# Half 0's attention moved a tile later in a macaron block, values placed straight from PSUM, one closing sum on VectorE

## The chip, the cores and the metric

One Trainium2 chip, all 8 cores, each with one sequence of 512 tokens and no traffic between them. The metric is the device time of the slowest core in microseconds. Before: median 148.79 of 3 runs (148.75 to 164.47).

## What is computed

For x of shape (8, 512, 128) in float32:

```python
x = x + 0.5 * ffn(layernorm(x))       # 8 experts, top 2 by softmax
x = x + attention(layernorm(x))       # linear attention, 8 heads of 16
x = x + 0.5 * ffn(layernorm(x))       # the same weights again

def ffn(x):
    probs = softmax(x @ gate_w.T + gate_b)
    gate = top-2 probabilities of each token, 0 elsewhere
    h = relu(x @ w1[e] + b1[e])       # 128 -> 512, every expert e
    return sum_e gate[:, e] * (h @ w2[e] + b2[e])

def attention(x):
    q, k, v = from rms_norm(x, gamma) @ w_q, w_kv
    phi(u) = [1, u, u_i * u_j / sqrt(2)]        # second Taylor expansion
    out = phi(q / 4) @ (phi(k)^T v) / max(phi(q / 4) . sum phi(k), 1e-5)
    return out @ w_out
```

## The kernel before

All experts run on all tokens. A core's 512 tokens are two halves of 256 (two tiles, or chunks, of 128 each). Each float32 product is three matmuls of rounded parts (high x high, high x low, low x high; `three`, L768 to L770): ACT rounds (`round_h`, L594), VectorE subtracts to get the low part (`split_h`, L1136).

The work of both layers is a list of 26 blocks, `ORDER` (13 a layer, in 32 units a layer), a block being one expert over one half or over both. The written order is by unit u, the same on every engine: TensorE does the first matmuls of unit u (`mm1`), what `misc(f, u)` names, then the second matmuls of unit u - 3 (`mm2`, LAG = 3). ACT rounds unit u, VectorE splits it. When a block's second matmuls are done, VectorE multiplies by the gate (`gate_y`, L1160) into `gy`, and GpSimd adds that to `acc` (`add_gated`, L524). The last block of each half (`CLOSING`) isn't added there: `transpose_sum` (L830, L834) turns `acc` and `gy` back to token order by matmuls with the identity into one PSUM tile (bank M or Q), and VectorE adds half of it to `x` (`add_ffn`, L1272).

In the first layer half 0 closes at unit 28, so its attention part starts inside the layer: `statistics` and `normed` on VectorE (`xa`, L1195) with a power on GpSimd between them (`inverse_deviation`, L470), `transpose_xn` at u = 30 into M, `round_xT` and `split_xT` to `nTh` and `nTl`, and `keys_values(0)` at u = 32 into banks Q and M. ACT copies each tile's 456 columns (keys, sums, values) to `kv` (`copy_kv`, L672, L675), then places the values in `vp` (`place_kv`, L680) and two more pieces in `phk` (L681, L682). VectorE (`key_features`, L1288 to L1291) and GpSimd (`key_pairs`, L552) build the products of keys in `phk`. Half 1 follows behind the layer: its keys and values are made from the raw residual (`transpose_raw`), with the deviation applied by ACT's copy. Query forms (`query_forms`, with ACT's `square`, L688) fill TensorE between these steps. `sum_keys` (L977) waits for features, pairs and values of a tile.

Behind the attention comes the second layer's normalisation: `statistics`, the power on GpSimd, `normed` for two tiles on VectorE, `transpose_xn` (L850), and the second layer. Ahead of everything TensorE runs 11 filler matmuls (`keep_busy`, L1087) and then `project_weights(0)` (L900, L906), whose result ACT rounds to the first weight. SP issues the loads and the two stores in a fixed order; the first weight is loaded from ACT's queue.

Of the kernel before, what the change touches and what calls it, by code (L numbers as in the profile page):

```python
# [182 lines left out]
def macaron(nc, x_d, gamma_d, wq_d, wkv_d, wo_d, gw_d, gb_d, w1_d, b1_d, w2_d, b2_d, out_d):  # L183
    with ExitStack() as ctx:
# [54 lines left out]
        kv = sb("kv", [P, TC, KVW])  # L239
# [3 lines left out]
        values = kv[:, :, C_V:KVW].rearrange("p c (h e) -> p c h e", h=HEADS)  # L243
# [55 lines left out]
        mhalf_ready, filler_ready = sem("mhalf_ready"), sem("filler_ready")  # L299
        bias4_ready, bias_ready, own_ready = sem("bias4_ready"), sem("bias_ready"), sem("own_ready")  # L300
# [289 lines left out]
        def _(act):  # L590
# [22 lines left out]

            def exps(r):
                act.wait_ge(shifted, r + 1)
                act.activation(ex[:, route_chunks(r), :], lg[:, route_chunks(r), :], ACT.Exp).then_inc(exp_done, 1)
# [52 lines left out]
            def copy_kv(g, c):  # L669
                act.wait_ge(kv_full, g * HC + c + 1)  # L670
                if g == 0:
                    act.activation(kv[:, c, :], KV_c[c], ACT.Copy).then_inc(kv_copied, 1)  # L672
                else:
                    act.wait_ge(rstd_ready, LN_ATTN + 2)
                    act.activation(kv[:, HC + c, :], KV_c[c], ACT.Copy, scale=rstd[:, HC + c:HC + c + 1]).then_inc(kv_copied, 1)  # L675

            def place_kv(t):

                act.wait_ge(kv_copied, t + 1)
                act.activation(vp[:, t, :, 0:DH], values[:, t, :, :], ACT.Copy)  # L680
# [18 lines left out]
            def ffn(f):  # L699
                for u in range(UNITS + LAG + 1):  # L700
# [9 lines left out]
                    if f == FFN1:  # L710
# [12 lines left out]
                        if u == 30:  # L723
                            round_xT(LN_ATTN)
                        if u in (32, 33):
                            copy_kv(0, u - 32)
                            place_kv(u - 32)
# [22 lines left out]
            square(0, 2)  # L750
            copy_kv(1, 0)
            copy_kv(1, 1)
            place_kv(HC)
# [5 lines left out]
            for p in range(QCH // 2 - 1):  # L759
                square(1, p)  # L760
            round_xT(LN2)
# [4 lines left out]
        def _(pe):  # L766
# [48 lines left out]
            def transpose_sum(i):  # L815


# [3 lines left out]
                elif i == 1:  # L821
                    pe.wait_ge(kv_copied, HC)
                elif i == NH:
                    pe.wait_ge(gT_plain, len(ROUTES))
                else:
                    pe.wait_ge(row_ready, len(PAIRS))
                out = sum_of(i)
                pe.wait_ge(acc_done, adds_before(q))
                for c in range(HC):
                    pe.matmul(out[:, c, :], acc[:, (i % NH * HC + c) * P:(i % NH * HC + c + 1) * P], ident[:, :],  # L830
                              start=(c == 0), stop=False)
                pe.wait_ge(gy_done, q + 1)
                for c in range(HC):
# [653 lines left out]
```

## Time and profile before

| What | Value |
|---|---|
| Median of 3 runs | 148.79 us |
| Profiled execution | 148.6 us, span of its slowest core 146.9 us |
| Spans of the 8 cores | 145.7 to 146.9 us |
| Granted TensorE clock, 8 cores | 0.998 to 1.000 |
| TensorE busy | 138.9 us, 95% |
| VectorE busy | 98.5 us, 67% |
| ScalarE busy | 69.7 us, 47% |
| GpSimd busy | 47.9 us, 33% |

The page and all views are of core 5, the slowest, unless another core is named; times in them count from the start of its span. An engine's busy time is what its instructions cover, waits excluded. A timeline row gives an instruction's start, its length, the engine, the line, what it writes and reads, and in brackets how long the engine was idle before it and whose work ended that. VectorE's instructions overlap by up to 0.1 us, TensorE's by more, so a start says more than an end. Fp32 matmuls that are not of rounded parts appear as two records each.

### The profile page before, as it was taken

What the parts mean: (1) busy time and instruction counts of PE and PEld (TensorE: products, weight loads), DVE (VectorE), ACT (ScalarE), POOL (GpSimd) and SP (SyncE); (2) the same over time, 40 slices, a digit from 0 to 9 for tenths busy, and PEclk for the clock granted to TensorE, in tenths of its full rate; (3) what the DMA queues carried; (4) which work ended last, traced back from release to release, by engine and by line L of the source; (5) the groups of instructions that cost most, each with busy time, mean ns of one, the idle gap of its engine ahead of it and who ended that gap; (6) DMA issues with size and microseconds to landing.
All of it is one profiled execution on the core that took longest, in us unless ns stands there. A gap on an engine that the chain in (4) does not pass through costs nothing.

```text
span 146.9 us, 2886 instructions; the slowest of 8 cores (145.7 to 146.9 us)
## 1 busy us (share of the span) xinstructions
PE 138.9 (95%) x1052; PEld 119.3 (81%) x1052; DVE 98.5 (67%) x253; ACT 69.7 (47%) x140; POOL 47.9 (33%) x73
## 2 busy tenths in 40 slices
PE   6999999999999999699979989999799999999992
PEld 6787977777789999698847578689699998888992
DVE  2648896575876766944594754997689747566562
ACT  3037658776754753344755044363343544344410
POOL 7406223346296393316750010000322024032030
PEclk9999999999999999999999999999999999999999
DMA  3669995184012442110000000001100037400602
GB/s 115 56 201 211 252 289 185 36 180 34 4 40 11 36 63 51 25 36 0 0 4 0 4 0 0 7 2 26 46 4 0 2 72 129 91 15 21 36 0 71
DMA packets 10119, 8.65 MB, mean 59 GB/s; under 512 B 1458, under 2 KB 8306, under 8 KB 10106
## 3 DMA queue, kind: packets, MB, share of 16 engines
q1 hardware_dynamic: 9962, 8.22, 27.3%
q10 hardware_dynamic: 144, 0.26, 0.6%
q8 instruction: 8, 0.13, 0.4%
q14 instruction: 5, 0.04, 0.1%
HBM read 8.16 MB, written 0.29 MB: 58 GB/s over the span
## 4 chain that ended last, share of the span: by engine, by line
PE 74%; issue 12%; DVE 8%; POOL 2%; ACT 2%; DVEq 0%; POOLq 0%; ACTq 0%
PE z L789 6%; PE z L794 6%; PE z L790 6%; PE y L770 6%; PE y L769 6%; PE y L768 6%; PE N L768 3%; PE y L1087 3%; PE N L770 3%; PE N L769 3%; PE DEN L794 3%; PE DEN L789 3%; PE DEN L790 3%; PE Q L900 3%; POOL rstd L470 2%
## 5 line engine op out<-in xcount | busy, mean ns | idle before, releaser
L594 ACT ACTIVATE hh<-z 128x512 fp32r<-128x512 f32 x46 | 27.5, 598 | 34.7 <-PE z L794 34.4
L1136 DVE SCALAR_TENSOR_TENSOR hl<-z,hh 128x512 fp32r<-128x512 f32 x46 | 31.6, 688 | 18.0 <-ACT hh L594 17.5
L524 POOL TENSOR_TENSOR acc<-acc,gy 128x256 f32<-128x256 f32 (+1 forms) x18 | 16.7, 930 | 42.7 <-DVE gy L1160 42.7
L768 PE MATMUL y<-hh,w2h 128*128 128x256 f32 (+1 forms) x72 | 24.3, 337 | 0.0
L789 PE MATMUL z<-xTh,w1h 128*128 128x256 f32 (+1 forms) x76 | 22.4, 313 | 0.3 <-DVE w1l L1267 0.3
L769 PE MATMUL y<-hl,w2h 128*128 128x256 f32 (+1 forms) x72 | 21.9, 304 | 0.0
L770 PE MATMUL y<-hh,w2l 128*128 128x256 f32 (+1 forms) x72 | 21.9, 304 | 0.0
L790 PE MATMUL z<-xTh,w1l 128*128 128x256 f32 (+1 forms) x76 | 21.6, 303 | 0.0
L794 PE MATMUL z<-xTl,w1h 128*128 128x256 f32 (+1 forms) x76 | 18.1, 303 | 0.0
L1136 DVE SCALAR_TENSOR_TENSOR hl<-DEN,hh 128x512 fp32r<-128x512 f32 x18 | 12.4, 690 | 7.8 <-ACT hh L594 7.6
L594 ACT ACTIVATE hh<-DEN 128x512 fp32r<-128x512 f32 x18 | 10.8, 598 | 11.5 <-PE DEN L794 11.3
L789 PEld LDWEIGHTS z<-xTh,w1h 128*128 128x128 f32 x76 | 14.3, 188 | 1.9 <-issue 0.6
L516 POOL TENSOR_TENSOR w2l<-stage,w2h 128x512 fp32r<-128x512 f32 x8 | 10.3, 1293 | 16.4 <-ACT w2h L640 16.4
L470 POOL TENSOR_TENSOR rstd<-var,mhalf 128x2 f32<-128x2 f32 x6 | 4.4, 726 | 32.7 <-DVE var L1186 28.3
L768 PEld LDWEIGHTS y<-hh,w2h 128*128 128x128 f32 x72 | 13.5, 188 | 1.8 <-issue 0.7
L769 PEld LDWEIGHTS y<-hl,w2h 128*128 128x128 f32 x72 | 13.6, 189 | 1.7 <-issue 1.2
L790 PEld LDWEIGHTS z<-xTh,w1l 128*128 128x128 f32 x76 | 14.3, 189 | 0.7
L770 PEld LDWEIGHTS y<-hh,w2l 128*128 128x128 f32 x72 | 13.5, 188 | 0.7
L794 PEld LDWEIGHTS z<-xTl,w1h 128*128 128x128 f32 x76 | 12.1, 189 | 0.7
L768 PE MATMUL N<-hh,w2h 128*128 128x256 f32 (+1 forms) x32 | 10.8, 336 | 0.0
L769 PE MATMUL N<-hl,w2h 128*128 128x256 f32 (+1 forms) x32 | 9.8, 307 | 0.0
L770 PE MATMUL N<-hh,w2l 128*128 128x256 f32 (+1 forms) x32 | 9.8, 307 | 0.0
(226 smaller groups left out, 283.9 us busy)
## 6 DMA issues: line engine op xcount, KB each, us to landing
stage<-in_w SPq DMA_DIRECT2D x15, 256.0 KB, 6.2
gate<-gates_dr SPq DMA_DIRECT2D x14, 128.0 KB, 4.6
gate<-gates_dr SPq DMA_DIRECT2D x6, 256.0 KB, 5.6
stage<-in_w ACTq DMA_DIRECT2D x1, 256.0 KB, 3.5
x<-in_x SPq DMA_DIRECT2D x2, 128.0 KB, 3.6
out<-x SPq DMA_DIRECT2D x2, 128.0 KB, 1.7
phq<-in_wkv SPq DMA_DIRECT2D x1, 128.0 KB, 6.2
phq<-in_wq SPq DMA_DIRECT2D x1, 64.0 KB, 6.6
```

The costliest lines, as they stand in the source:

```text
L470: pool.tensor_tensor(rstd[:, chunks(o % NH)], var[:, chunks(o % NH)], mhalf[:, :], ALU.pow).then_inc(rstd_ready, 1)
L516: pool.tensor_tensor(part_lo[n][rows], stage[rows, n, :], part_hi[n][rows].bitcast(F32), ALU.subtract).then_inc(w_lo[n], 1)
L524: pool.tensor_tensor(acc[:, tokens(q)], acc[:, tokens(q)], gy[:, q % 2, 0:width(q)], ALU.add).then_inc(acc_done, 1)
L594: act.activation(hh[:, v % RING, :], z_of(v), ACT.Relu).then_inc(h_hi, 1)
L768: pe.matmul(out, a_hi, b_hi, start=start, stop=False)
L769: pe.matmul(out, a_hi, b_lo, start=False, stop=False)
L770: return pe.matmul(out, a_lo, b_hi, start=False, stop=stop)
L789: pe.matmul(out[:, cc * w:(cc + 1) * w], w1h[:, e, col], x_hi, start=(cc == 0), stop=False)
L790: pe.matmul(out[:, cc * w:(cc + 1) * w], w1l[:, e, col], x_hi, start=False, stop=False)
L794: mm = pe.matmul(out[:, cc * w:(cc + 1) * w], w1h[:, e, col], x_lo, start=False, stop=(cc == len(cols) - 1))
L900: mm = pe.matmul(projected(e), less_last[:, :], stage[:, 2 * e, :], start=True, stop=(e >= COLUMN_EXPERTS))
L1136: dve.scalar_tensor_tensor(hl[:, v % RING, :], z_of(v), 0.0, hh[:, v % RING, :].bitcast(F32), ALU.max, ALU.subtract).then_inc(h_lo, 1)
```

## The change

- `kv` holds 328 columns instead of 456. The values are placed into `vp` by ACT straight from PSUM, and what reuses the banks waits for `v_copied` where it waited for `kv_copied`.
- Half 0's attention steps stand one unit later in the written order (transposes, rounding, split, keys and values, copies, key features of tile 0).
- `transpose_sum` is split in `transpose_acc` and `transpose_last`. For half 0 of both layers VectorE adds `acc` to `gy` first (`sum_done`), and only that sum is transposed. At the end half 1's `acc` is transposed first.
- Half 1's keys and values come ahead of query form 2, ACT's copies of them ahead of the square of that form, and the variance ahead of the raw split on VectorE.
- The second layer's first normalisation subtracts the mean while GpSimd computes the power; then VectorE scales tile 0 and ACT tile 1.
- 8 fillers instead of 11.

```diff
@@ -236,11 +236,10 @@
-        kv = sb("kv", [P, TC, KVW])
+        kv = sb("kv", [P, TC, C_V])
-        values = kv[:, :, C_V:KVW].rearrange("p c (h e) -> p c h e", h=HEADS)
@@ -611,6 +611,12 @@
+            def scale_second(o):
+                t = o % NH * HC + 1
+                act.wait_ge(x_centred, 1)
+                act.wait_ge(rstd_ready, o + 1)
+                act.activation(xn[:, t, 0:D - 1], xn[:, t, 0:D - 1], ACT.Copy, scale=rstd[:, t:t + 1]).then_inc(second_scaled, 1)
...
             def exps(r):
@@ -668,16 +674,16 @@
                 act.wait_ge(kv_full, g * HC + c + 1)
-                if g == 0:
-                    act.activation(kv[:, c, :], KV_c[c], ACT.Copy).then_inc(kv_copied, 1)
-                else:
+                if g > 0:
                     act.wait_ge(rstd_ready, LN_ATTN + 2)
-                    act.activation(kv[:, HC + c, :], KV_c[c], ACT.Copy, scale=rstd[:, HC + c:HC + c + 1]).then_inc(kv_copied, 1)
+                act.activation(kv[:, g * HC + c, :], KV_c[c][:, 0:C_V], ACT.Copy,
+                               scale=rstd[:, HC + c:HC + c + 1] if g > 0 else 1.0).then_inc(kv_copied, 1)
...
+                values = KV_c[t % HC][:, C_V:KVW].rearrange("p (h e) -> p h e", h=HEADS)
+                act.activation(vp[:, t, :, 0:DH], values, ACT.Copy, scale=rstd[:, t:t + 1] if t >= HC else 1.0)
                 act.wait_ge(kv_copied, t + 1)
-                act.activation(vp[:, t, :, 0:DH], values[:, t, :, :], ACT.Copy)
                 act.activation(phk[:, t, :, FA + FB_LIN:FA + FB_ONE], kw[:, t, :, 0:DH], ACT.Copy)
@@ -720,11 +726,11 @@
                             round_weights(ROUND_UNITS.index(u))
-                        if u == 30:
+                        if u == 31:
                             round_xT(LN_ATTN)
-                        if u in (32, 33):
-                            copy_kv(0, u - 32)
-                            place_kv(u - 32)
+                        if u in (33, 34):
+                            copy_kv(0, u - 33)
+                            place_kv(u - 33)
                     else:
@@ -747,9 +753,9 @@
             square(0, 1)
-            square(0, 2)
             copy_kv(1, 0)
             copy_kv(1, 1)
+            square(0, 2)
             place_kv(HC)
@@ -758,6 +764,7 @@
                 square(1, p)
+            scale_second(LN2)
             round_xT(LN2)
@@ -812,27 +819,32 @@
-            def transpose_sum(i):
...
+            def transpose_acc(i):
...
+                q = CLOSING[i]
+                if i == 1:
+                    pe.wait_ge(v_copied, HC)
+                else:
+                    pe.wait_ge(row_ready, len(PAIRS))
+                pe.wait_ge(acc_done, adds_before(q))
+                for c in range(HC):
+                    pe.matmul(sum_of(i)[:, c, :], acc[:, (HC + c) * P:(HC + c + 1) * P], ident[:, :],
+                              start=(c == 0), stop=False)
...
+            def transpose_last(i):
...
                     pe.wait_ge(wkv_ready, 1)
-                elif i == 1:
-                    pe.wait_ge(kv_copied, HC)
                 elif i == NH:
                     pe.wait_ge(gT_plain, len(ROUTES))
+                if i % NH == 0:
+                    pe.wait_ge(sum_done, i // NH + 1)
                 else:
-                    pe.wait_ge(row_ready, len(PAIRS))
-                out = sum_of(i)
-                pe.wait_ge(acc_done, adds_before(q))
+                    pe.wait_ge(gy_done, q + 1)
                 for c in range(HC):
-                    pe.matmul(out[:, c, :], acc[:, (i % NH * HC + c) * P:(i % NH * HC + c + 1) * P], ident[:, :],
-                              start=(c == 0), stop=False)
-                pe.wait_ge(gy_done, q + 1)
-                for c in range(HC):
-                    mm = pe.matmul(out[:, c, :], gy[:, q % 2, c * P:c * P + P], ident[:, :],
-                                   start=False, stop=(c == HC - 1))
+                    mm = pe.matmul(sum_of(i)[:, c, :], gy[:, q % 2, c * P:c * P + P], ident[:, :],
+                                   start=(i % NH == 0 and c == 0), stop=(c == HC - 1))
                 mm.then_inc(res_full, 1)
@@ -843,9 +855,11 @@
                 if o == LN_ATTN + 1:
-                    pe.wait_ge(kv_copied, TC)
+                    pe.wait_ge(v_copied, TC)
                 out = N if o == LN1 + 1 else M
                 for c in range(HC):
+                    if o == LN2 and c == 1:
+                        pe.wait_ge(second_scaled, 1)
                     src = xa[:, c, :] if LN_ATTN <= o < LN2 else xn[:, o % NH * HC + c, :]
@@ -940,7 +954,7 @@
                 else:
-                    pe.wait_ge(kv_copied, HC)
+                    pe.wait_ge(v_copied, HC)
                 tok = [slice(g * TH + c * P, g * TH + c * P + P) for c in range(HC)]
@@ -1057,10 +1071,10 @@
                     if u == 28:
-                        transpose_sum(0)
-                    if u == 30:
+                        transpose_last(0)
+                    if u == 31:
                         transpose_xn(LN_ATTN)
-                    if u == 32:
+                    if u == 33:
                         keys_values(0)
@@ -1087,19 +1101,20 @@
             pe.wait_ge(filler_ready, 1)
-            keep_busy(11)
+            keep_busy(8)
             pe.wait_ge(ident_ready, 1)
...
             ffn(FFN1)
-            transpose_sum(1)
+            transpose_acc(1)
+            transpose_last(1)
             query_forms(0, 0)
...
             query_forms(0, 1)
+            keys_values(1)
             query_forms(0, 2)
-            keys_values(1)
             pe.wait_ge(attn_cst, 2)
@@ -1123,8 +1138,9 @@
             ffn(FFN2)
-            transpose_sum(NH)
-            transpose_sum(2 * NH - 1)
+            transpose_acc(2 * NH - 1)
+            transpose_last(NH)
+            transpose_last(2 * NH - 1)
@@ -1159,6 +1175,10 @@
                                          ALU.add, ALU.mult).then_inc(gy_done, 1)
+                if q in CLOSING and ORDER[q][0] == 0:
+                    dve.wait_ge(gy_done, q + 1)
+                    dve.wait_ge(acc_done, adds_before(q))
+                    dve.tensor_tensor(out, acc[:, tokens(q)], out, ALU.add).then_inc(sum_done, 1)
@@ -1195,6 +1215,18 @@
                 ins.then_inc(normed_ready, 1)
...
+            def centred(o):
+                for c in range(HC):
+                    t = o % NH * HC + c
+                    ins = dve.tensor_scalar(xn[:, t, 0:D - 1], x[:, t, 0:D - 1], mv[:, t, 0:1], None, ALU.subtract)
+                ins.then_inc(x_centred, 1)
...
+            def scaled(o):
+                t = o % NH * HC
+                dve.wait_ge(x_centred, 1)
+                dve.wait_ge(rstd_ready, o + 1)
+                dve.tensor_scalar(xn[:, t, 0:D - 1], xn[:, t, 0:D - 1], rstd[:, t:t + 1], None, ALU.mult).then_inc(normed_ready, 1)
@@ -1348,7 +1380,7 @@
                         gate_values(0)
-                    if u == 31:
+                    if u == 32:
                         split_xT(LN_ATTN)
@@ -1393,7 +1425,7 @@
                         normed(LN_ATTN)
-                    if u == 34:
+                    if u == 35:
                         key_features(0, 0)
@@ -1430,10 +1462,9 @@
             add_ffn(RES1 + 1, 1)
-            moments(LN_ATTN + 1)
+            statistics(LN_ATTN + 1)
             dve.wait_ge(raw_hi, 1)
             dve.tensor_tensor(xTl[:, half(1)], M[:, 0:TH], xTh[:, half(1)].bitcast(F32), ALU.subtract).then_inc(raw_lo, 1)
-            variance(LN_ATTN + 1)
             key_features(0, 1)
@@ -1447,7 +1478,8 @@
             statistics(LN2)
-            normed(LN2)
+            centred(LN2)
+            scaled(LN2)
             split_xT(LN2)
```

## Rows read from the trace of the kernel before

**Rows 1.** Page: busy share; busy us, mean ns, idle us before.

```profile
PE 138.9 (95%) x1052; PEld 119.3 (81%) x1052; DVE 98.5 (67%) x253; ACT 69.7 (47%) x140; POOL 47.9 (33%) x73
...
L1136 DVE SCALAR_TENSOR_TENSOR hl<-z,hh 128x512 fp32r<-128x512 f32 x46 | 31.6, 688 | 18.0 <-ACT hh L594 17.5
```

**Rows 2.** Waits of TensorE, 60 to 88 us: us in total, times, longest.

```profile
PE N L977 <- DVE stage L1291: 1.1, 2, 0.8
PE M L850 <- DVE xn L1195: 0.6, 1, 0.6
```

**Rows 3.** Timeline of TensorE, layer 1 ends: start, us, idle before.

```profile
62.20 0.44 PE L850 MATMUL M<-ident,xa 128*128 128x128 f32 x2 [1.15 <-DVE xa L1195]
...
64.53 0.37 PE L947 MATMUL Q<-wkv_h,nTh 128*128 128x456 f32 x1
```

**Rows 4.** Timeline of TensorE, first 10 us.

```profile
1.12 5.06 PE L1087 MATMUL y<-filler 128*128 128x128 f32 x22 [1.12 <-DVE filler L1419]
5.98 1.45 PE L900 MATMUL Q<-stage,less_last 128*128 128x512 f32 x2
...
8.70 0.83 PE L1087 MATMUL y<-filler 128*128 128x128 f32 x6
9.84 0.38 PE L789 MATMUL z<-xTh,w1h 128*128 128x256 f32 x1 [0.30 <-DVE w1l L1267]
```

**Rows 5.** Chain of waits at the end; then GpSimd's timeline there.

```profile
143.73 0.46 PE Q L834 x4
...
144.29 0.42 DVE x L1272
...
140.39 1.29 POOL L524 TENSOR_TENSOR acc<-acc,gy 128x512 f32<-128x512 f32 x1 [4.30 <-DVE gy L1160]
```

**Rows 6.** DMA issues of core 3: KB each, us to landing.

```profile
stage<-in_w ACTq DMA_DIRECT2D x1, 256.0 KB, 3.9
```

**Rows 7.** Timeline of VectorE, 58 to 70 us.

```profile
58.70 0.41 DVE L1272 SCALAR_TENSOR_TENSOR x<-M,x 128x256 f32<-128x256 f32 x1
...
60.16 0.16 DVE L1183 SCALAR_TENSOR_TENSOR var<-mv,flat 128x2 f32<-128x2 f32 x1
...
67.09 0.22 DVE L1290 TENSOR_TENSOR stage<-kv 128x64 f32<-128x64 f32 x1
67.22 0.28 DVE L1291 SCALAR_TENSOR_TENSOR stage<-kv 128x128 f32<-128x128 f32 x1
...
69.41 0.42 DVE L1272 SCALAR_TENSOR_TENSOR x<-M,x 128x256 f32<-128x256 f32 x1 [0.83 <-PE M L834]
```

**Rows 8.** ScalarE: timeline; one group by form.

```profile
65.36 0.55 ACT L672 ACTIVATE kv<-Q 128x456 f32<-128x456 f32 x1 [0.71 <-PE Q L951]
...
72.87 0.64 ACT L675 ACTIVATE kv<-Q,rstd 128x456 f32<-128x456 f32 x1 [0.49 <-POOL rstd L470]
...
L658 ACT ACTIVATE phq<-phq,gam_q 128x128 f32<-128x128 f32 x3 | 1.2, 394 | 0.0
```

**Rows 9.** Timeline of GpSimd, product pairs of half 0.

```profile
68.06 3.59 POOL L552 TENSOR_TENSOR stage<-kv 128x896 f32<-128x896 f32 x2
```

**Rows 10.** Timelines of VectorE and GpSimd, two meetings.

```profile
12.41 1.19 DVE L1335 TENSOR_TENSOR gwf<-gwr,gwb 127x8 f32<-127x8 f32 x1
...
12.31 1.27 POOL L516 TENSOR_TENSOR w2l<-stage,w2h 128x512 fp32r<-128x512 f32 x1 [5.39 <-ACT w2h L640]
...
73.54 0.74 DVE L1288 TENSOR_TENSOR stage<-kv 128x560 f32<-128x560 f32 x1 [1.33 <-ACT kv L675]
...
74.96 0.89 DVE L1291 SCALAR_TENSOR_TENSOR stage<-kv 128x128 f32<-128x128 f32 x1
```

**Rows 11.** Timelines, GpSimd at both normalisations, VectorE at the first.

```profile
86.44 0.69 POOL L470 TENSOR_TENSOR rstd<-var,mhalf 128x2 f32<-128x2 f32 x1 [10.74 <-DVE var L1186]
...
5.89 0.34 DVE L1195 TENSOR_SCALAR xn<-x,mv,rstd 128x127 f32<-128x127 f32 x1
...
5.96 0.69 POOL L470 TENSOR_TENSOR rstd<-var,mhalf 128x2 f32<-128x2 f32 x1
```

More of the change, by code:

```diff
@@ L299, in macaron @@
         mhalf_ready, filler_ready = sem("mhalf_ready"), sem("filler_ready")
+        x_centred, second_scaled, sum_done = sem("x_centred"), sem("second_scaled"), sem("sum_done")
         bias4_ready, bias_ready, own_ready = sem("bias4_ready"), sem("bias_ready"), sem("own_ready")
```

## The prediction

> **What bounds the kernel now.** I read the head of the page first: TensorE is busy 95% of the span [rows 1], so time is won only where it waits, where it does work that can go, or ahead of its first useful matmul and behind its last. The table of all cores comes next in the profile section: spans lie between 145.7 and 146.9 us at a full granted clock, so one core can stand for all. Then TensorE's waits between 60 and 88 us [rows 2]: the largest are two stops of together 1.1 us on DVE's key features. A third is 0.6 us on `xn`, ahead of the second layer. The timeline adds one of 1.15 us on `xa`, ahead of the transposes at 62.20 [rows 3]. At either end of the span the chain of waits is plain TensorE work: eleven warm-up fillers [rows 4], and four groups of identity matmuls of which the last takes 0.46 us [rows 5].
>
> **Start: 8 fillers for 11.** 22 records (two per filler) take 5.06 us, 0.23 each, against 0.83 us for six records a little later, 0.11 from start to start and a tail [rows 4]: the engine begins at its lower level (1.2 GHz) and comes to the higher one (2.4 GHz) during the first projection, which here took 1.45 us. Behind it ACT rounds the first weight, DVE splits it, and the first real matmul starts at 9.84 [rows 4]. Three fillers at the low level are 6 x 0.23 = 1.38 us, but then 1.38 us of other work runs at the low level that ran at the high one before, if the level rises when it rose. So half comes back: 0.69 us. The weights don't stop it: the latest landing among the cores is core 3's, issued at 0.80 and 3.9 us under way, so at 4.7 us [rows 6], and the eight fillers end at 1.12 + 16 x 0.23 = 4.8. **-0.69.** The weight loads behind start earlier too, since the bias placement that SP waits for follows the same projection.
>
> **Closing sum of half 0 on VectorE, first layer.** Two of four identity matmuls go (about 0.45 us of TensorE by [rows 5]). The new addition of 256 columns costs DVE about 0.42 us, as the residual addition does [rows 7]; it lies in unit 27, where DVE waits for ACT's `hh` anyway (17.5 us in all over 46 instructions, [rows 1]), and the next `hl` slips by under 0.2 us with three units of lag behind it. GpSimd writes only (memsets) at that time. So: nothing on DVE. TensorE arrives earlier at the `xa` transposes and waits there.
>
> **Half 0's attention one tile later.** `xa` comes off DVE in a chain that starts at 58.70 and doesn't move, and ends just ahead of 62.20 [rows 3, 7]. TensorE is free of unit 30 at 62.20 - 1.15 - 0.45 = 60.6. Now mm2(27) and mm1(31), 0.7 us each (three such pieces and the transposes fill 62.20 to 64.53, [rows 3]), stand ahead of the transposes: 62.0. They run at 62.2 as before, but 1.4 us of work is already done. Keys and values of half 0 start at 63.85 instead of 64.53; their inputs follow the transposes on ACT and DVE by the steps they follow them now, and the low half, wanted 0.4 us behind the start, is there at 64.1. The first layer's matmuls end 1.4 us earlier; its last gate, 1.31 us ahead of the residual at 69.41 [rows 7], comes at 66.7.
>
> **Values from PSUM.** The copy shrinks from 456 to 328 columns. It takes 0.55 us now [rows 8]; the short one lies between 0.40 (in proportion) and 0.55 (no gain), and I take 0.44, since a part of it is fixed. The first placing no longer waits for it. The price is that bank M is held until both tiles are placed: ACT starts at 64.66, 0.9 us a tile, so 66.5; TensorE is ready at 66.5 as well. Nothing to pay: were ACT late, gate 12, which ends at 67.2, covers 0.2 us, as the acc transposes of 0.45 us come first. If that cover is gone, each further 0.1 us delays the residual by as much.
>
> **The new meeting of GpSimd and DVE.** This decides the size. GpSimd's product pairs of half 0 are two operations of 1.8 us, 68.06 to 71.65 [rows 9]. DVE's key features of tile 0 ran before them, at 67.09 and 67.22 [rows 7]. In the change, GpSimd's acc for the last but one gate ends at about 65.4, so the pairs run 65.3 to 68.9, while DVE comes to those key features at 67.1, behind its last gate and ahead of the residual. Both have two inputs in SBUF. What such a meeting costs is in [rows 10]: a DVE operation over 8 elements, issued at 12.41, ends at 13.60, when GpSimd's at 12.31 to 13.58 has ended; it waited out the whole of it. The product of 560 elements at 73.54 takes 0.74 alone, and the 128-element one behind takes 0.89 against 0.28 undisturbed [rows 7, 10]. So both features are over at 69.2, and the residual comes at 69.1 (DVE overlaps by 0.08) instead of 69.41. Without the meeting it would come at 67.9.
>
> From there: residual done 69.5, raw transposes 69.6, ACT's rounding 70.4 (its square is long done), variance, now ahead of the raw split, at 70.7 (1.6 us from the residual's start, as from 58.70 to 60.16 + 0.16 [rows 7]), rstd from 70.8 to 71.5 (0.69 [rows 11]), raw split done 71.1. Half 1's keys now stand in front of a query form and are full at 71.5; ACT's scaled copy of 328 columns is done at 72.1 (456 take 0.64 [rows 8], so 0.46 to 0.64; I take 0.53). DVE's key features of half 1 began at 73.54 [rows 10]; now 72.12. Everything to the second normalisation hangs on them and shifts along: **-1.42.** The two stops before the key sums shrink in it; they aren't counted twice.
>
> **Second normalisation.** `centred` uses the time in which DVE waited for rstd (86.44 + 0.69, [rows 11]). Then DVE scales one part, 0.34, and ACT the other, about 0.40 by its scaled activation of 128 columns [rows 8], so the parts are ready at 87.5 and 87.6 instead of both at 87.8 (86.44 + 0.69, and 0.60 for DVE's two). The last transpose starts 0.2 us earlier: **-0.21.** Here a row speaks against a rule. In the first normalisation DVE's `xn` of 127 columns (5.89) and GpSimd's pow (5.96) overlap, and each keeps its length, 0.34 and 0.69 [rows 11]; so I let `centred` and pow overlap freely.
>
> The Trainium skill (SBUF — State Buffer, Who interferes with whom) says that a tensor_scalar with input and output in SBUF can take both ports and then excludes GpSimd for a whole instruction. By that rule `centred` and pow would queue and the sum would come to 146.0 instead of 145.9; the trace does not agree for this form, by the pair of [rows 11].
>
> **End.** Four groups of identity matmuls become three; half 1's acc goes first, so one 0.45 us group less lies ahead of the last residual at 144.29 [rows 5]. The added DVE sum waits for the last acc (140.39 + 1.29 = 141.7, [rows 5]) and ends at 142.15, ahead of the last gate. **-0.43.** SP has half a microsecond between the two stores; it can take 0.43 less.
>
> **Sum.** 0.69 + 1.42 + 0.21 + 0.43 = 2.75. The profiled execution took 148.6 (span 146.9 and 1.7 around it), 0.1% under the median of 148.79. 148.6 - 2.75 = **145.9 us**.
>
> **Rivals.**
> A, the meeting costs nothing (GpSimd gets the second pair operation in behind both key features, or doesn't hold DVE off for 1.8 us). Residual at 67.9, keys of half 1 full at 70.4, DVE's features at 71.0 instead of 72.12: 144.8. For it: no operation of 1.8 us meets one of DVE's in the trace. Against: the 8-element row. 0.22.
> B, `centred` and pow exclude each other after all: pow, issued 0.08 behind var, waits for `centred` part 0 and blocks part 1 until 87.3; transposes at 87.8, the gain falls from 0.21 to under 0.1, and the time is 146.0. 0.08, since [rows 11] show the same two forms undisturbed. This is the Trainium skill's rule named above.
> C, the level of the clock depends on those fillers and rises 1.4 us of work later, so the start gives nothing: 146.6. 0.16.
> D, slower: the projection meets a pause at 4.8 us (weights after it, by more than core 3's 4.7) and the engine stays at 1.2 GHz. Each us of such TensorE work costs 0.5 us; it cancels the whole gain from 5.5 us of it (to about 12.5 us), and comes out 2% slower from 11.5 us; to 20 us it would be about 152. For: the fillers exist. Against: stops of 1.15 us later leave the granted clock at 1.00. 0.04.
>
> **Numbers.** My forecast has 0.50, with 145.3 to 146.5 as its own range (the ACT estimates, semaphore steps and whether the cover at bank M holds). A measurement tells about 2% from no change, 145.8 here: nearly on my forecast, so of its 0.50 about 0.21 lies beyond; with A and a part of B faster has 0.45, within 2% 0.51, slower 0.04. The range takes in A and C: 144.6 to 146.9.
>
> **What would show it.** First real matmul at 9.15 (else C or D, with L900 and L906 longer). TensorE transposes `xa` with a wait under 0.4 us. DVE's L1290/L1291 counterparts of tile 0 at 67.1 lasting together about 2 us (forecast) or 0.5 (A). First 560-element product at about 71.4 on this core with the start's 0.69 taken off. `xn`'s two parts on two engines, ending within 0.1 us of each other. Three identity groups at the end. Wrong if TensorE waits at a place that has no wait now: bank M after the first layer, above all.

## The result, and the profile after

The changed kernel takes **146.5 us** (median of 4 runs, 146.29 to 147.05) beside 148.77 for the kernel before: a ratio of 0.9857, 95% interval 0.9832 to 0.9881. A second set of runs gave 146.23 and 0.9833 (0.9817 to 0.9849). That is a gain of 1.4% to 1.7%, under the 2% which the prediction takes as the least that a measurement tells from no change, though both intervals leave out 1. The forecast was 145.9 with a range of 144.6 to 146.9. The profiled execution took 146.29 us; its slowest core, core 0, spans 144.2. So 2.7 us went from the span, which is the sum of the prediction, and 0.4 us came back in a place that no term of it named: the time of an execution less the span of its slowest core, called the time outside the span below, was 1.7 us and is now 2.09.

The head of the changed kernel's page:

```profile
span 144.2 us, 2865 instructions; the slowest of 8 cores (143.4 to 144.2 us)
PE 137.7 (95%) x1038; PEld 117.5 (81%) x1038; DVE 100.6 (70%) x256; ACT 69.9 (49%) x141; POOL 47.8 (33%) x73
```

TensorE has 14 matmuls less and 1.2 us less busy time than in [rows 1]; VectorE has gained 2.1 us, of which 1.6 is one operation, below.

To say where the rest went, each core's timelines were cut at the same seven events. The table gives the us from one event to the next; within 0.05 us each stage is the same on all cores (single ones differ by up to 0.35), except the start, where mean and latest are given. The earliest cores are at 8.53 before and 8.24 after.

| stage | before | after | predicted change |
|---|---|---|---|
| to the first expert's first matmul | 9.31, latest 9.84 | 8.62, latest 9.23 | -0.69 |
| to the residual of half 0 (DVE `x`) | 48.85 | 48.85 | 0 |
| to the last gate of layer 1 | 9.40 | 8.02 | -1.4 |
| to the residual of half 1 | 1.31 to 1.37 | 2.36 | +1.1 |
| to DVE's first 560-element product | 4.13 | 3.09 | -1.1 |
| to the transposes of `xn` | 14.29 | 14.05 | -0.21 |
| to the last `x` | 56.48 | 56.02 | -0.43 |

**Start.** TensorE's timeline, core 0, the counterpart of [rows 4]:

```profile
1.12 3.79 PE L1101 MATMUL y<-filler 128*128 128x128 f32 x16 [1.12 <-DVE filler L1451]
4.70 1.92 PE L914 MATMUL Q<-stage,less_last 128*128 128x512 f32 x2
6.62 1.20 PE L920 MATMUL Q<-ident,b_col 128*128 128x128 f32 x8
7.66 0.39 PE L1101 MATMUL y<-filler 128*128 128x128 f32 x2
...
9.23 0.39 PE L796 MATMUL z<-xTh,w1h 128*128 128x256 f32 x1 [0.30 <-DVE w1l L1299]
```

And two of these steps on core 5 of the kernel before:

```profile
7.37 1.06 PE L906 MATMUL Q<-ident,b_col 128*128 128x128 f32 x8
8.26 0.39 PE L1087 MATMUL y<-filler 128*128 128x128 f32 x2
```

The projection starts 1.28 us earlier, and the first expert 0.61. From start to start, 0.53 us of the difference came back from the projection (1.92 us instead of 1.45) to the eight records of the bias, and 0.15 in these.

**Half 0's attention.** TensorE's timeline at the end of layer 1, the counterpart of [rows 3]:

```profile
61.59 0.44 PE L864 MATMUL M<-ident,xa 128*128 128x128 f32 x2 [0.25 <-DVE xa L1215]
...
63.24 0.37 PE L961 MATMUL Q<-wkv_h,nTh 128*128 128x456 f32 x1
```

This core's residual of half 0 comes at 58.07. So the transposes stand 3.52 us behind it, as before (3.50), but TensorE waits 0.25 us for them instead of 1.15, and the keys start 5.17 us behind it instead of 5.83.

**The meeting.** GpSimd's timeline and then VectorE's, core 0:

```profile
64.71 3.66 POOL L552 TENSOR_TENSOR stage<-kv 128x896 f32<-128x896 f32 x2
...
66.07 0.48 DVE L1176 SCALAR_TENSOR_TENSOR gy<-y,b2c,gate 128x256 f32<-128x256 f32 x1 [2.14 <-PE y L777]
66.47 0.21 DVE L1322 TENSOR_TENSOR stage<-kv 128x64 f32<-128x64 f32 x1
66.60 1.91 DVE L1323 SCALAR_TENSOR_TENSOR stage<-kv 128x128 f32<-128x128 f32 x1
68.43 0.41 DVE L1304 SCALAR_TENSOR_TENSOR x<-M,x 128x256 f32<-128x256 f32 x1
```

The first feature slips in between GpSimd's two pair operations (the second starts at 66.49). The second feature takes 1.91 us instead of the 0.28 of [rows 7], and ends 0.14 us after GpSimd's second (64.71 + 3.66 = 68.37). The residual stands behind it in VectorE's order, and TensorE waits for the residual: in the view of its waits this stop of 0.9 us is now the longest from 60 to 88 us.

```profile
PE M L871 <- DVE x L1304: 0.9, 1, 0.9
PE M L864 <- DVE xn L1229: 0.3, 1, 0.3
PE M L864 <- DVE xa L1215: 0.3, 1, 0.3
```

**Second normalisation and end**, in the timelines of core 0:

```profile
84.25 0.48 DVE L1222 TENSOR_SCALAR xn<-x,mv 128x127 f32<-128x127 f32 x2
84.42 0.69 POOL L470 TENSOR_TENSOR rstd<-var,mhalf 128x2 f32<-128x2 f32 x1 [10.74 <-DVE var L1206]
85.21 0.40 ACT L618 ACTIVATE xn<-xn,rstd 128x127 f32<-128x127 f32 x1 [0.28 <-POOL rstd L470]
85.22 0.28 DVE L1229 TENSOR_SCALAR xn<-xn,rstd 128x127 f32<-128x127 f32 x1 [0.49 <-POOL rstd L470]
85.56 0.44 PE L864 MATMUL M<-ident,xn 128*128 128x128 f32 x2 [0.32 <-DVE xn L1229]
...
139.54 0.43 DVE L1181 TENSOR_TENSOR gy<-acc,gy 128x256 f32<-128x256 f32 x1 [0.23 <-POOL acc L524]
139.99 0.60 PE L831 MATMUL Q<-ident,acc 128*128 128x128 f32 x4
140.43 0.61 PE L846 MATMUL M<-ident,gy 128*128 128x128 f32 x4
140.88 0.61 PE L846 MATMUL Q<-ident,gy 128*128 128x128 f32 x4
```

`centred` and GpSimd's power (pow) overlap, and neither is longer for it. At the end three groups of identity matmuls stand where four stood, with the added sum (139.54) done before they need it.

### The profile page after: what moved, and what is told of

It is laid out like the page before. It is cut to its first block, busy times and chain, and to the rows that moved or that the text cites. A ratio compares the mean times of both kernels' runs of the same rounds, so it can differ in the third digit from the quotient of the medians.

```text
span 144.2 us, 2865 instructions; the slowest of 8 cores (143.4 to 144.2 us)
## 1 busy us (share of the span) xinstructions
PE 137.7 (95%) x1038; PEld 117.5 (81%) x1038; DVE 100.6 (70%) x256; ACT 69.9 (49%) x141; POOL 47.8 (33%) x73
## 2 busy tenths in 40 slices
DMA packets 10119, 8.65 MB, mean 60 GB/s; under 512 B 1458, under 2 KB 8306, under 8 KB 10106
## 4 chain that ended last, share of the span: by engine, by line
PE 72%; issue 16%; DVE 5%; POOL 4%; ACT 1%; POOLq 0%; DVEq 0%
PE z L796 6%; PE y L776 5%; PE y L777 5%; PE y L775 5%; PE z L801 5%; PE z L797 5%; PE N L775 3%; PE Q L914 3%; PE N L776 3%; PE N L777 3%; PE y L1101 3%; PE DEN L801 2%; PE DEN L796 2%; PE DEN L797 2%; PE N L991 2%
## 5 line engine op out<-in xcount | busy, mean ns | idle before, releaser
L594 ACT ACTIVATE hh<-DEN 128x512 fp32r<-128x512 f32 x18 | 10.8, 600 | 11.0 <-PE DEN L801 10.8
L775 PE MATMUL N<-hh,w2h 128*128 128x256 f32 (+1 forms) x32 | 10.8, 339 | 0.0
```

What stands on the lines that cost most here:

```text
L594: act.activation(hh[:, v % RING, :], z_of(v), ACT.Relu).then_inc(h_hi, 1)
L775: pe.matmul(out, a_hi, b_hi, start=start, stop=False)
```

## The experiments

**a0, again as it is** (a second profile and a base on the chip of the first experiments).

> The changed kernel again, unaltered, beside the kernel before on one chip. Theory (the gain inside the span is what the prediction said, 2.7 us, but 0.4 us more lies outside the span than in the one execution of before that was profiled): time 146.3 to 146.6, about 2.1 us above its slowest core's span, 1.4% to 1.6% faster than before. Rival (the gain really is 2.7 us and the first timing was unlucky): 145.9 to 146.1.

Measured: 146.23 (145.75 to 146.29), 2.05 to 2.14 us outside the span in its four executions, where the kernel before has 1.68 to 1.79 in each of more than thirty. So the difference belongs to the program. Its first experts start at 8.32 us on average and at 8.72 at the latest, 0.3 and 0.5 us sooner than in the first profile of the same kernel (8.62 and 9.23); all stages behind the start are the same.

**e1, is it the meeting?** Tile 0's key features go behind the raw split of half 1; all else stays.

```diff
-                    if u == 35:
-                        key_features(0, 0)
...
-            key_features(0, 1)
+            for c in range(HC):
+                key_features(0, c)
             for c in range(HC):
                 key_features(1, c)
```

> Key features of tile 0 moved behind the raw split on VectorE, so that they no longer meet GpSimd's 1.8 us pair product ahead of the residual of half 1. Theory (GpSimd holds VectorE off for its whole operation, and the residual waits for nothing else): residual 1.1 us earlier (at 67.35 where the changed kernel has 68.43), key features of half 1 1.1 us earlier, time 1.1 us lower, 145.4. Rival (bank M or ScalarE sets the residual or the copies of half 1, the meeting costs little): under 0.3 us lower.

Measured: gate to residual 1.29 us instead of 2.36, and the product 0.10 later behind the residual (3.19): -0.97 inside the span. The median is 145.54, only 0.7 under that of a0, as the runs scatter with their starts (145.24 to 147.31). Timelines of core 1, GpSimd and then VectorE:

```profile
65.02 3.61 POOL L552 TENSOR_TENSOR stage<-kv 128x896 f32<-128x896 f32 x2
...
66.40 0.48 DVE L1176 SCALAR_TENSOR_TENSOR gy<-y,b2c,gate 128x256 f32<-128x256 f32 x1 [2.15 <-PE y L777]
67.68 0.42 DVE L1304 SCALAR_TENSOR_TENSOR x<-M,x 128x256 f32<-128x256 f32 x1 [0.80 <-PE M L846]
68.14 0.49 DVE L1190 BATCH_NORM_STATS2 stats<-x 128x6 f32<-128x128 f32 x2
```

The same GpSimd pair (to 68.63) runs under the gate, the residual and bn_stats, and none of them is longer. The gate and the residual take their matrix from PSUM and bn_stats has one input. So it is not GpSimd that the residual can't pass; it is the feature, with both inputs in SBUF, that was put in front of it. The Trainium skill (SBUF — State Buffer, Who interferes with whom) has this distinction: two SBUF inputs contend with a GpSimd instruction that reads SBUF; at most one does not, as long as the operation is in no mode that takes both ports. The three operations here and the feature agree with it; e3 below adds a case with one input.

**e2, fillers, 11 again.** `keep_busy(8)` becomes `keep_busy(11)`.

> The changed kernel with 11 fillers again instead of 8. Theory (half of what the three fillers take at the lower clock level comes back): first real matmul 0.6 to 0.7 us later on a core whose clock rises at the same place, time 0.6 us higher, 147.1. Rival (the rise waits for the fillers' work): no difference, 146.5.

Measured: 147.04 (146.55 to 147.22); the first expert starts at 9.57 on average and at 9.92 at the latest. Against the first profile of the changed kernel the three fillers cost 0.95 and 0.69, against that of a0, taken on the same chip, 1.25 and 1.20: the start differs from one execution of a program to the next by about as much as half of what is looked for. Over all profiles in which no weight came late enough to cost time, the average start is 8.32 to 8.93 with 8 fillers (eight profiles, 8.65 in the mean) and 9.31 to 9.57 with 11 (three profiles, 9.43), so about 0.8. The stages behind the start are unmoved. Rival C, by which the start gives nothing, falls.

**f4, fillers, 6, and the second normalisation as before** (the stages are far apart and read by themselves).

```diff
-            keep_busy(8)
+            keep_busy(6)
...
-            centred(LN2)
-            scaled(LN2)
+            normed(LN2)
```

> The changed kernel with two edits that lie in stages far apart and are read there: the second normalisation is whole on DVE again, and 6 fillers stand where 8 stand. Theory for the normalisation: from the first 560-element product to the transposes of xn 14.29 us again instead of 14.05 (+0.24). Rival: the two halves on two engines gave nothing and the 0.24 came from elsewhere in the stage: then it stays at 14.05. Theory for the fillers: they would end at 1.12 + 12 x 0.23 = 3.9 us, ahead of the first weight's landing (4.2 to 4.7), so the stop on the weight takes what they give: the first matmul of the first expert moves by under 0.2 us on average, and a core with a late weight pays in full, up to 2 us. Rival: half of 4 x 0.23 = 0.46 us earlier on every core, as from 11 to 8. Time 146.3 to 146.8 by the theory, 146.0 by the rivals.

Measured: the stage to the transposes is 14.28, so the normalisation is worth 0.24, as the theory had it. For the fillers theory and rival were both wrong: the start is not equal but 0.9 us later on average (9.51; 8.56 to 10.63), and the median is 147.55. Core 1:

```profile
1.12 2.93 PE L1098 MATMUL y<-filler 128*128 128x128 f32 x12 [1.12 <-DVE filler L1448]
4.88 2.05 PE L911 MATMUL Q<-stage,less_last 128*128 128x512 f32 x2 [0.83 <-DMA stage<-in_w]
6.72 0.42 PE L852 MATMUL DEN<-ident,b1c 128*32 128x128 f32 x1
6.93 1.92 PE L917 MATMUL Q<-ident,b_col 128*128 128x128 f32 x8
...
9.49 1.41 PE L1098 MATMUL y<-filler 128*128 128x128 f32 x6
```

The fillers end before the weight is there, TensorE stands for 0.83 us, and what follows up to the first expert runs at the lower level: eight records take 1.92 us and six fillers 1.41, where core 0 of the changed kernel takes 1.20 and 0.83. Two cores whose weight came in time (the projection at 4.02 and 4.13) take 2.05 us for it as well and begin the first expert at 8.95 and 9.17, no sooner than with 8 fillers. The column of the granted clock shows 1.00 in these stretches all the same; in the first ten us the level has to be read from the durations. So the reason that the prediction gave against rival D, later stops that leave the granted clock at 1.00, is no evidence on the start. This is rival D's mechanism, and the 8 fillers are not clear of it. In the ten profiles with 8 fillers, six cores of 80 had to wait for the weight. In f2 (below) two waited until 5.43 and 5.44 us and began the first expert at 10.8; core 5 of s1 waited longer still:

```profile
6.12 2.04 PE L916 MATMUL Q<-stage,less_last 128*128 128x512 f32 x2 [1.22 <-DMA stage<-in_w]
8.17 1.58 PE L922 MATMUL Q<-ident,b_col 128*128 128x128 f32 x8
11.16 0.39 PE L798 MATMUL z<-xTh,w1h 128*128 128x256 f32 x1 [0.30 <-DVE w1l L1301]
```

These cores make their executions longer: the spans are 1.3 us (f2) and 1.9 us (s1) above those of the next slowest cores. Of the other three none starts its first expert later than the latest core whose weight came in time. One of them, core 7 of e3, stood for 0.92 us, longer than f2's two (0.53 and 0.54), and its projection ran at the higher level all the same; its first expert starts with that of core 2 (9.35), which did not wait:

```profile
5.82 1.10 PE L914 MATMUL Q<-stage,less_last 128*128 128x512 f32 x2 [0.92 <-DMA stage<-in_w]
...
9.33 0.38 PE L796 MATMUL z<-xTh,w1h 128*128 128x256 f32 x1 [0.30 <-DVE w1l L1299]
```

So a stop ahead of the projection does not by itself keep the level low; what decides between these cores the runs do not show. With 11 fillers TensorE is busy until 5.1 to 6.0 us, and no wait of this kind stands in the three profiles with 11 (before, e2, s2).

**e3, half 0's attention a tile earlier, as before** (units 30 to 34 for 31 to 35 on TensorE, ScalarE and VectorE).

> The changed kernel with half 0's attention steps back in their old units (transposes at 30, keys and values at 32, features of tile 0 at 34), all else as changed. Theory (the move pays mainly by releasing GpSimd earlier, which then computes half 1's deviation 0.9 us earlier): wait of 1.5 us for xa is back, residual of half 1 0.3 to 0.4 us later, deviation of half 1 0.9 us later because the pair products end later, time 0.7 to 1.0 us higher. Rival (the new meeting of GpSimd and VectorE eats the move whole): 0 to 0.4 us higher.

Measured: 147.62 (147.41 to 149.22), so +1.4 against a0 and +1.1 against the first set; the stages give +1.2, more than expected. The wait for `xa` is back (1.6 us). In the stages: 1.38 to the last gate, -1.02 since the features are over before the pair starts, and +0.84 behind the residual, which the theory didn't have. Core 2:

```profile
67.59 3.59 POOL L552 TENSOR_TENSOR stage<-kv 128x896 f32<-128x896 f32 x2
...
70.21 1.00 DVE L1201 TENSOR_SCALAR flat<-mv 128x2 f32<-128x2 f32 x1
71.25 0.16 DVE L1203 SCALAR_TENSOR_TENSOR var<-mv,flat 128x2 f32<-128x2 f32 x1
...
71.49 0.70 POOL L470 TENSOR_TENSOR rstd<-var,mhalf 128x2 f32<-128x2 f32 x1 [0.30 <-DVE var L1203]
```

With the pair at its old place a tensor_scalar of two elements meets it: 1.00 us instead of 0.17, until the pair ends at 71.18, and the whole chain of half 1's normalisation waits. It has one tensor input, not two, so two inputs in SBUF are not a condition for being held off. So the parts of the change are not additive: the earlier variance needs the earlier pair. The trace of before holds a small sign of this. The same operation, in its old order, takes 0.24 us there and ends as the pair of [rows 9] does (71.65):

```profile
71.44 0.24 DVE L1181 TENSOR_SCALAR flat<-mv 128x2 f32<-128x2 f32 x1
```

**e4, half 1's keys, squares and variance in the old order**, and then two of the three one at a time, on e1 as base (f2, f3).

```diff
 # ScalarE (e4)
+            square(0, 2)
             copy_kv(1, 0)
             copy_kv(1, 1)
-            square(0, 2)
 # TensorE (e4, f2)
-            keys_values(1)
             query_forms(0, 2)
+            keys_values(1)
 # VectorE (e4, f3)
-            statistics(LN_ATTN + 1)
+            moments(LN_ATTN + 1)
             dve.wait_ge(raw_hi, 1)
...
+            variance(LN_ATTN + 1)
```

> The changed kernel with half 1's order as before: query form 2 in front of the keys and values on TensorE, its square in front of the copies on ScalarE, variance behind the raw split on VectorE. Theory (of the 1.05 us by which the residual of half 1 and its first key product came closer, about half is this order, the rest is GpSimd being free of its pair products when the variance comes): residual to first product 3.5 to 3.7 us instead of 3.09. Rival (order alone made the 1.05): 4.1.

> The changed kernel with tile 0's key features behind the raw split (as in e1), and on TensorE alone the old order again: the query form stands in front of half 1's keys and values. Theory: the keys' last matmul comes six matmuls of 0.11 us, so 0.69 us, later, and ACT's copy and DVE's product with them: from the residual of half 1 to the first 560-element product 3.8 instead of 3.19 us (+0.6), so about 146.3. Rival: TensorE would have waited there anyhow for something else, and the stage keeps its 3.2. A second question is the time outside the span: e4, which undid three orders together, had 1.69 us of it and the changed kernel 2.05 to 2.19. If TensorE's order is what decides it, this kernel shows 1.7 and the median is about 145.9; if not, 2.1.

> The changed kernel with tile 0's key features behind the raw split (as in e1), and on DVE alone the old order again: the variance of half 1 behind the raw split instead of in front of it. Theory: the variance comes 0.34 us later (the split's 0.43 less overlap) and GpSimd's pow with it; ACT's scaled copy has about 0.23 us of slack, since it waits for TensorE's keys, so the first product comes 0.1 us later (3.3 instead of 3.19). Rival: no slack, +0.34 (3.5). The time outside the span: if DVE's order is what takes e4's down to 1.69, this kernel shows 1.7 and its median lies about 0.3 us under e1's, at 145.2; if not, 2.1 and 145.6.

Measured, residual to product: e4 (one execution) 3.69 for the 3.09 of the changed kernel (+0.60, as expected); f2 3.57 for e1's 3.19 (+0.38, less than expected: in e1 TensorE stands some 0.26 us ahead of the keys for ScalarE's rounding, and in the old order it does the query form in that time); f3 3.94 (+0.75, far more than either theory). VectorE in f3, core 1:

```profile
68.22 0.43 DVE L1465 TENSOR_TENSOR xTl<-M,xTh 128x256 fp32r<-128x256 f32 x1 [0.45 <-ACT xTh L754]
68.56 0.16 DVE L1201 TENSOR_SCALAR flat<-mv 128x2 f32<-128x2 f32 x1
68.76 0.16 DVE L1203 SCALAR_TENSOR_TENSOR var<-mv,flat 128x2 f32<-128x2 f32 x1
...
69.91 0.54 ACT L679 ACTIVATE kv<-Q,rstd 128x328 f32<-128x328 f32 x1 [1.11 <-POOL rstd L470]
```

The theory counted the split's own time. But VectorE also stands 0.45 us for ScalarE's rounding ahead of the split, and in the old order the variance stands that out with it: it comes 2.2 us behind the residual instead of 1.5. Of the two orders that were undone singly the variance's is worth more; ScalarE's was not undone alone. They don't add up to e4's 0.60, and need not: e4 stands on the changed kernel, whose residual comes a us later than that of e1, on which f2 and f3 stand. What each order is worth in the changed kernel itself is not shown.

The other result is in the time outside the span. f3 took 145.89 in median (145.87 to 145.94), with 1.69 to 1.77 us outside the span; e4 had 1.69; f2 2.09 and 2.12. Of the three orders, VectorE's brings it down.

**s1, s2 and g1, what is outside the span?** Two kernels, of one execution each, had tested the first idea, the three semaphores that the change adds: the changed kernel with three of its semaphores merged into others (one of them shown), and the kernel before with three unused ones more.

```diff
 # s1
-        gates_padded = sem("gates_padded")
+        gates_padded = ones_set
 # s2
+        unused = [sem(f"unused{n}") for n in range(3)]
```

> The changed kernel with three pairs of GpSimd's one-use semaphores merged (the waits count to two), so that it has as many semaphores as the kernel before. Theory (semaphores cost outside the span): time minus span 1.71 to 1.79. Rival (program): 2.05 to 2.15 as in the changed kernel.

> The kernel before with three more semaphores allocated that nothing uses. In all executions so far the time stands 1.71 to 1.79 us above the slowest core's span for the kernel before and 2.04 to 2.19 for the changed kernel and its variants, which have three semaphores more. Theory (each semaphore costs something outside the span): time minus span 2.05 to 2.15, stages inside the span as before. Rival (it is the program's length or the place of its instructions, not the number of semaphores): 1.71 to 1.79.

Measured: 2.05 us outside the span in s1 (148.25 in all, because of core 5's late weight above), 1.77 in s2. The idea falls. After f3, the instructions of VectorE were counted in the traces, waits that stand alone included. In the old order the wait ahead of the split stands alone. The last kernel is e1 with one memset more, at a place where VectorE idles:

```diff
             dve.memset(b1_col[:, :, :, :], 0.0).then_inc(b1_col_zeroed, 1)
+            dve.memset(idle[:, :], 0.0)
```

> e1 (tile 0's key features behind the raw split) with one memset of 128x1 more on DVE, behind the two that it does at 0.9 and 1.2 us, where it waits 2 us for x anyway. The question is the time outside the span. The traces count the instructions of VectorE, waits included: 303 in the kernel before and 309 in e4 and f3 (1.68 to 1.79 us outside the span), 308 in the changed kernel, e1, e2, e3, f2 and w1 (2.04 to 2.19), 306 in f4 (1.91 to 2.00). e4 and f3 have their 309th instruction because the wait ahead of the raw split then stands alone. Theory: what decides is how many instructions VectorE has, not their order; with 309 here too the time outside the span falls to 1.7, nothing inside changes (slowest core 143.2 to 143.5), and the median is 145.1 +- 0.2. Rival: it is the order around the raw split, or the separate wait; then 2.1 stays and the median is 145.5.

Measured: **145.19 us** (145.11 to 145.27, 5 runs), ratio 0.9763 (0.9749 to 0.9776), with 1.69 to 1.77 us outside the span in all five. The timeline of core 7 and the head of the page:

```profile
1.23 0.91 DVE L1450 MEMSET b_col<- 128x1024 f32 x1 [0.16 <-issue]
2.09 0.06 DVE L1451 MEMSET idle<- 128x1 f32 x1
4.46 0.49 DVE L1190 BATCH_NORM_STATS2 stats<-x 128x6 f32<-128x128 f32 x2 [2.32 <-DMA x<-in_x]
...
span 143.5 us, 2866 instructions; the slowest of 8 cores (142.1 to 143.5 us)
```

A memset of 0.06 us that nobody waits for gives back the 0.35 us, with spans as in e1. So it isn't the order; one instruction more on VectorE is enough. Over all kernels 303 or 309 instructions there go with 1.7, 308 with 2.1, and 306 with 1.9 to 2.0 (f4 alone, which differs on TensorE and ScalarE too). It doesn't grow with the number of instructions, as 309 has less than 308. Why these numbers, and whether the time lies ahead of the first instruction or behind the last, the traces don't show. This stays open. It is the fastest of all kernels here.

**w1, does the width of `centred` matter?** Rival B fell already by the trace; what could have saved it was that 127 columns aren't 128. Here `centred` works on all 128 columns and into `xa`.

```diff
-                    ins = dve.tensor_scalar(xn[:, t, 0:D - 1], x[:, t, 0:D - 1], mv[:, t, 0:1], None, ALU.subtract)
+                    ins = dve.tensor_scalar(xa[:, c, :], x[:, t, :], mv[:, t, 0:1], None, ALU.subtract)
```

> The changed kernel with the centring of the second normalisation over 128 columns (even) into a free tile, instead of 127; the result is the same. Theory (127 columns is no obstacle to exclusion: GpSimd's power holds the port only shortly, so the two overlap at any width): centring and power keep 0.48 for two and 0.69, stages as in the changed kernel. Rival (only an even width takes both ports, and then power and centring wait for each other): one of them is stretched by 0.1 to 0.6 us and the transposes behind come 0.1 to 0.4 us later.

Measured (one execution): 146.41; core 3's rows have the lengths of the changed kernel's:

```profile
84.39 0.48 DVE L1222 TENSOR_SCALAR xa<-x,mv 128x128 f32<-128x128 f32 x2
84.56 0.69 POOL L470 TENSOR_TENSOR rstd<-var,mhalf 128x2 f32<-128x2 f32 x1 [10.75 <-DVE var L1206]
```

## Why the prediction was right, and where it was not

**Start, -0.69.** Held in mechanism: about half of the 1.28 us came back where the level had not yet risen. The size held as an average, about 0.8 over all profiles (e2). That the first two profiles differ by 0.69 to the hundredth is chance, as a0 alone would have given 0.99 (9.31 and 8.32). That the weights "don't stop it" held on all cores of the profiled execution, but not in every execution. The 4.7 us of core 3 [rows 6] was one landing; elsewhere a core's projection had to wait until 4.9, 5.4, 5.8 and 6.1. Rival D was priced by a low level that lasts for 5 us and more, and so at 0.04 for the whole kernel; what occurs is smaller and more frequent, 1.3 and 1.9 us in two of the ten profiled executions with 8 fillers.

**Closing sum of half 0 in layer 1, nothing.** Held: 48.85 before and after, and TensorE's gain went into the wait on `xa`, as written; e3, with the steps in their old units, waits 1.6 us there for the 1.15 of before.

**Half 0's attention and values from PSUM.** Held to 0.02 us at the keys' start; the short copies took 0.45 and 0.54 for the 0.44 and 0.53 taken. Bank M cost nothing: ScalarE had placed both tiles by 65.5, and TensorE began to reuse the bank at 65.87. No run has the values from PSUM alone, so their share is not shown apart.

**The meeting.** Held in mechanism and size: the two features lasted 2.04 us (66.47 to 68.51) for about 2. Rival A, that it costs nothing, falls; e1 shows what it would have given, 0.97 us. The prediction wrote in its favour that no operation of 1.8 us meets one of VectorE's in the trace. That was a misreading: the residual at 69.41 [rows 7] and what follows it lie under the pair of [rows 9], most of it undisturbed. What the prediction did not see is that the meeting lies in the order of VectorE's work and could be avoided by it: the key sums that want the features start 3.8 us behind the residual (e1, core 0: 66.33 and 70.16).

**Half 1 up to the product.** From the residual of half 0 to the product 14.88 us became 13.47: -1.41 for -1.42. Behind the residual of half 1 it rests on the order of half 1's steps (e4: 0.60 of 1.04 us) and on GpSimd's pair being out of the way of the variance, which e3 shows (0.84 us when it is not).

**Second normalisation, -0.21, and end, -0.43.** -0.24 and -0.46. Rival B falls: the pow of two elements and the tensor_scalars around it did not hold each other off, at 127 columns or at 128. By the Trainium skill (SBUF — State Buffer, Who interferes with whom) a tensor_scalar can take both ports, and whoever issues first has the shared pair for the whole instruction. For GpSimd's pair products the traces agree, by the 1.91 us and by the 1.00 us of e3. For pow they differ, and not at `centred` alone, where no run shows whether it takes both ports: in the changed kernel the two key features behind the raw split, with both inputs in SBUF, keep their 0.22 and 0.29 us under the pow of half 1.

```profile
70.13 0.71 POOL L470 TENSOR_TENSOR rstd<-var,mhalf 128x2 f32<-128x2 f32 x1 [1.77 <-DVE var L1203]
70.43 0.29 DVE L1323 SCALAR_TENSOR_TENSOR stage<-kv 128x128 f32<-128x128 f32 x1
```

**The sum, and the step that failed.** The terms gave 2.75 and the spans fell by 2.7. The step that failed is the one before the subtraction: "span 146.9 and 1.7 around it". The 1.7 was carried over as if it were the same for every program. It measured 2.05 to 2.14 in the changed kernel, and that 0.39 is nearly the whole distance from 145.9 to the 146.29 of the profiled execution. The 0.2 from there to the median lies inside the span: the other three executions span 144.3 to 145.0. The stages behind the start are constant in all profiles, so the start is the likely place, but these three have no trace. By g1 the time outside the span is worth 0.35 us and depends on VectorE's program; why, stays open.

## What to carry to other kernels

Where an operation of VectorE is moved, look at what GpSimd runs at the new place, and at what stands behind it: an operation with both inputs in SBUF, or a tensor_scalar from SBUF to SBUF, that meets a long GpSimd one (1.8 us here) should have nothing urgent in its queue behind it. Put what others wait for in front of a wait, not behind it: the wait's idle time counts, beside the work that stands there. Cut warm-up work only down to the latest landing of its data over several executions, not of one; and take the time around the span from runs of the changed kernel before explaining the last tenths.

## What the runs showed of the hardware that was not expected

- The time outside the span changes with VectorE's program, between 1.7 and 2.1 us, and one idle memset moved it by 0.35.
- GpSimd's pair product (1.83 us) held off a VectorE scalar_tensor_tensor with both inputs in SBUF (1.91 us for 0.28) and a tensor_scalar of two elements with one (1.00 us for 0.17), each until GpSimd's operation ended, and left operations with an input in PSUM and bn_stats alone; its pow of two elements (0.69 to 0.71 us) held nobody off, not even a feature with both inputs in SBUF.
- The first weight of 256 KB was there by 4.02 us on one core and only at 6.12 on another; with a stop of 0.83 us ahead of the projection, 2.9 us of fillers left TensorE at the lower level until past 10 us. With 3.8 us of fillers, stops of 0.5 us were followed by the lower level on two cores (f2), and one of 0.92 us by the higher level on another (e3).
